# Decoder layer with a mixture of experts: the down product moved to the head of each expert step, the last expert rows stored and gathered at another place, and the attention's first step set amid the last shared group's drain

### What does this kernel compute?

```python
def _mlp(x, wg, wd, ng, nd):                      # every expert, and the shared one
    y = _bitlinear(x, wg, ng)                     # rms norm, rounding to 255 levels, ternary weights
    g, u = jnp.split(y, 2, axis=-1)
    return _bitlinear(jax.nn.silu(g) * u, wd, nd)
...
T = B * S                                         # 2048 tokens, 8 experts, top 2, I = 128
shared = _mlp(xf, sWg, sWd, sNg, sNd) * jax.nn.sigmoid(xf @ W_shared_gate)
...
C = min(int(1.5 * I), T // E)                     # 192 rows for each expert
xg = xpad[dispatch]
out = jax.vmap(_mlp)(xg, Wg, Wd, Ng, Nd)
routed = jnp.zeros((T + 1, H), xf.dtype).at[dispatch.reshape(-1)].add((wslot[..., None] * out).reshape(-1, H))[:T]
return (routed + shared).reshape(B, S, H)
...
x = x + _L0_attn_ref(_layernorm(x, axis=-1), ...)   # the experts
x = x + _L0_xattn_ref(_layernorm(x, axis=-1), ctx_2048, ...)
x = x + _L0_ffn_ref(_layernorm(x, axis=-1), ...)
```

### Which lines change?

In each expert step TensorE does the down product of group n - 2 first, ahead of the gate/up product of group n. VectorE multiplies its result out ahead of the gated product of group n (for the last expert group ahead of the hidden scales of group n - 1; in step 7 at the head of the step) and no longer at the end of the step. The loop has eight steps and no longer nine: the last shared group's hidden rows are copied back, multiplied by the down weights and put out inside the attention's steps -1 and 0. GpSimd starts the gathers after the fifth root and sets the other two roots between them; the last gather of pair 1 stands in step -1. VectorE waits for the gathers itself, where GpSimd waited before and passed it on.

```diff
--- before.py
+++ after.py
@@ -294,7 +294,6 @@
         sw_round = sem("sw_round")
         xg_in = [sem(f"xg_in{g}") for g in range(XG)]
         y_out = [sem(f"y_out{g}") for g in range(XG)]
-        y_here = sem("y_here")
         yg_in = [sem(f"yg_in{p}") for p in range(NT // 2)]
         fw_in, fwtot_ps, aw_in = sem("fw_in"), sem("fwtot_ps"), sem("aw_in")
         ctx_here = [sem("ctx_even"), sem("ctx_odd")]
@@ -510,23 +509,14 @@
                 nc.gpsimd.tensor_tensor(m2[:, n % 2, 2, :], m2[:, n % 2, 1, :], minus_half[:, 0:G],
                                         ALU.pow).then_inc(e_r, 1)
 
-            def gather(p):
-                for j in (2 * p, 2 * p + 1):
-                    for k in range(2):
-                        nc.gpsimd.indirect_dma_start(
-                            yg[:, k, j, :], None, y_dram,
-                            bass.IndirectOffsetOnAxis(ap=tok_slot[:, k, j:j + 1], axis=0)).then_inc(yg_in[p], 16)
-
-
-            for n in range(NGR):
-                square_root(n)
-            for g in range(XG):
-                pool.wait_ge(y_out[g], 16)
-            pool.wait_ge(choice_ready, 2)
-            gather(0)
-            gather(1)
-            pool.wait_ge(yg_in[0], 64)
-            pool.sem_inc(y_here, 1)
+            def gather(p, rows=range(4)):
+                for i in rows:
+                    k, j = i // 2, 2 * p + i % 2
+                    nc.gpsimd.indirect_dma_start(
+                        yg[:, k, j, :], None, y_dram,
+                        bass.IndirectOffsetOnAxis(ap=tok_slot[:, k, j:j + 1], axis=0)).then_inc(yg_in[p], 16)
+
+
 
             def centre_rows(n):
 
@@ -583,6 +573,18 @@
                 if ffn_pair(n + 2) is not None:
                     centre_rows(n + 2)
 
+            for n in range(NGR - 2):
+                square_root(n)
+            for g in range(XG):
+                pool.wait_ge(y_out[g], 16)
+            pool.wait_ge(choice_ready, 2)
+            gather(0, (0, 1))
+            square_root(NGR - 2)
+            gather(0, (2, 3))
+            gather(1, (0, 1))
+            square_root(NGR - 1)
+            gather(1, (2,))
+
             for p in range(-1, NP + 2):
                 ahead, here, _back, last = pairs_at(p)
                 if last is not None:
@@ -603,9 +605,8 @@
                     pool.wait_ge(a_var, ahead + 1)
                     v = bvar[:, ahead % 2]
                     nc.gpsimd.tensor_tensor(v[:, :, 1], v[:, :, 0], minus_half[:, 0:2], ALU.pow).then_inc(a_rstd, 1)
-                if p + 2 < NP:
-                    pool.wait_ge(yg_in[p + 2], 64)
-                    pool.sem_inc(y_here, 1)
+                if p == -1:
+                    gather(1, (3,))
                 if p + 3 < NP:
                     gather(p + 3)
                 if p == NP - 1:
@@ -856,12 +857,33 @@
             nc.vector.tensor_reduce(wscale[:, :, :], by_expert[:, :, :, :], AX.X, ALU.add).then_inc(wscale_done, 1)
 
 
+            def group_out(last):
+
+                shared, g, tiles, b = group_parts(last)
+                if not shared and g >= 2:
+                    dve.wait_ge(y_out[g - 2], 16)
+                for t in range(G):
+                    if t % 2 == 0:
+                        dve.wait_ge(e_dn, 2 * last + 1 + t // 2)
+                    src = bank[2 + t // 2][:, (t % 2) * H:(t % 2 + 1) * H]
+                    scale = m2[:, b, 8, t:t + 1]
+                    if shared:
+                        xt = x_sb[:, g * G + t, :]
+                        nc.vector.scalar_tensor_tensor(out=xt, in0=src, scalar=scale, in1=xt, op0=ALU.mult,
+                                                       op1=ALU.add).then_inc(e_out, 1)
+                    else:
+                        nc.vector.tensor_scalar(y_st[:, g % 2, t, :], src, scale, None,
+                                                ALU.mult).then_inc(e_out, 1)
+
             ahead_up(0)
             for m in GATE_UP_JOBS:
                 round_weights(m)
 
-            for n in range(NGR + 2):
+            LAST_EXPERT = FIRST + XG - 1
+            for n in range(NGR + 1):
                 ahead, here, back, last = groups_at(n)
+                if n == NGR:
+                    group_out(last)
                 if back is not None:
                     shared, g, tiles, b = group_parts(back)
                     s, u = m1[:, b], m2[:, b]
@@ -869,6 +891,8 @@
                     up_rms = mark(nc.vector.tensor_tensor(u[:, 4, :], u[:, 2, :], s[:, 5, :], ALU.mult))
                 if ahead is not None and n != 0:
                     ahead_rows(ahead)
+                if last == LAST_EXPERT:
+                    group_out(last)
                 if back is not None:
 
                     shared, g, tiles, b = group_parts(back)
@@ -892,6 +916,8 @@
                 if ahead is not None and n != 0:
                     ahead_scales(ahead)
                     ahead_up(ahead)
+                if last is not None and last != LAST_EXPERT and n != NGR:
+                    group_out(last)
                 if here is not None:
 
                     shared, g, tiles, b = group_parts(here)
@@ -927,23 +953,6 @@
                         clip_weights(m)
                 if n == 1:
                     clip_weights(DOWN_JOB)
-                if last is not None:
-
-                    shared, g, tiles, b = group_parts(last)
-                    if not shared and g >= 2:
-                        dve.wait_ge(y_out[g - 2], 16)
-                    for t in range(G):
-                        if t % 2 == 0:
-                            dve.wait_ge(e_dn, 2 * last + 1 + t // 2)
-                        src = bank[2 + t // 2][:, (t % 2) * H:(t % 2 + 1) * H]
-                        scale = m2[:, b, 8, t:t + 1]
-                        if shared:
-                            xt = x_sb[:, g * G + t, :]
-                            nc.vector.scalar_tensor_tensor(out=xt, in0=src, scalar=scale, in1=xt, op0=ALU.mult,
-                                                           op1=ALU.add).then_inc(e_out, 1)
-                        else:
-                            nc.vector.tensor_scalar(y_st[:, g % 2, t, :], src, scale, None,
-                                                    ALU.mult).then_inc(e_out, 1)
             link(nc.vector.memset(block_mean[:, :], 0.0))
             for half in range(2):
                 own = slice(half * L, half * L + L)
@@ -1041,7 +1050,7 @@
                                                    in1=gamma_sb[:, :], op0=ALU.subtract,
                                                    op1=ALU.mult).then_inc(a_h1, 1)
                 if ahead is not None:
-                    dve.wait_ge(y_here, ahead + 1)
+                    dve.wait_ge(yg_in[ahead], 64)
                     add_expert_rows(ahead, 0)
                 if p == NP - 1:
                     row_stats(0)
@@ -1113,6 +1122,8 @@
                     nc.vector.scalar_tensor_tensor(out=bvar[:, r, :, 2], in0=bmv[:, r, :, 0], scalar=-1.0,
                                                    in1=bvar[:, r, :, 1], op0=ALU.mult,
                                                    op1=ALU.mult).then_inc(a_nmr, 1)
+                if p == -1:
+                    group_out(NGR - 1)
                 if p - 1 in FFN_JOB_AT:
                     clip_weights(FFN_JOB_AT[p - 1])
                 if last is not None:
@@ -1200,7 +1211,13 @@
             whole_rows(0)
             rows_transposed(0)
             nc.scalar.activation(tst_act[:, 1:2], magic[:, 0:1], ACT.Silu, scale=0.0).then_inc(act_chain, 1)
-            for n in range(NGR + 2):
+            def hidden_transposed(n):
+                act.wait_ge(e_t2, n + 1)
+                free(act, e_dn, 2 * (n - 1))
+                nc.scalar.activation(hT[:, n % 2].rearrange("p t i -> p (t i)"), bank[6][:, :], ACT.Identity,
+                                     bias=magic[:, 1:2]).then_inc(e_hT, 1)
+
+            for n in range(NGR + 1):
                 ahead, here, back, _last = groups_at(n)
                 begun = list({0: GATE_UP_JOBS, 1: (DOWN_JOB,)}.get(n, ()))
                 if here is not None:
@@ -1235,12 +1252,8 @@
                     rows_transposed(ahead)
                 if begun:
                     less_magic(begun.pop(0))
-                if back is not None:
-                    b = back % 2
-                    act.wait_ge(e_t2, back + 1)
-                    free(act, e_dn, 2 * (back - 1))
-                    nc.scalar.activation(hT[:, b].rearrange("p t i -> p (t i)"), bank[6][:, :], ACT.Identity,
-                                         bias=magic[:, 1:2]).then_inc(e_hT, 1)
+                if back is not None and n != NGR:
+                    hidden_transposed(back)
                 for m in begun:
                     less_magic(m)
 
@@ -1355,6 +1368,8 @@
                         ins = nc.scalar.activation(xln[:, ahead % 2, b, :], x_sb[:, ahead * 2 + b, :], ACT.Identity,
                                                    bias=v[:, 2:3], scale=v[:, 1:2])
```

(41 more changed lines are left out.)

### What did one profiled run look like?

The page is one execution under the profiler, slowest core; times in us unless marked ns, Lnnn a source line. Parts: engine busy times, 40 slices in busy tenths (PEclk is TensorE's granted clock), DMA queues, the critical chain, the costliest instruction groups (busy, mean ns, idle before and its releaser), DMA issues.

```text
span 311.5 us, 4220 instructions
## 1 busy us (share of the span) xinstructions
PE 193.8 (62%) x1106; PEld 114.5 (37%) x1106; DVE 225.4 (72%) x635; ACT 224.5 (72%) x492; POOL 145.3 (47%) x263
## 2 busy tenths in 40 slices
PE   0861450553457642768978849848567768877853
PEld 0210440342335410454646426533224444434442
DVE  4668679938988786745797889972886896877622
ACT  1577976598887963478767967972557997989772
POOL 6550078110111157777546632483068678675330
PEclk9995565566776775557695885985987998979879
DMA  6999977660043123235456340000000000110011
GB/s 181 341 348 346 179 194 198 212 225 0 0 130 123 36 66 103 68 96 87 83 76 67 71 66 0 1 1 0 2 0 17 22 32 17 35 37 17 17 36 50
DMA packets 24775, 27.87 MB, mean 89 GB/s; under 512 B 3888, under 2 KB 21808, under 8 KB 24752
## 3 DMA queue, kind: packets, MB, share of 16 engines
q1 hardware_dynamic: 22640, 21.81, 23.4%
q0 software_dynamic: 2112, 5.79, 10.3%
HBM read 21.79 MB, written 5.80 MB: 89 GB/s over the span
## 4 chain that ended last, share of the span: by engine, by line
POOL 19%; DVE 18%; PE 18%; issue 15%; ACT 12%; SPq 10%; DMA 6%; POOLq 0%; DVEq 0%; ACTq 0%
POOL raw_region L516 5%; SPq L416 5%; PE bank L1494 4%; DMA x_sb<-in_x_dram 3%; SPq L417 3%; ACT work_region L1149 2%; PE bank L1528 2%; PE bank L1402 2%; DVE work_region L981 2%; ACT work_region L1219 2%; PE bank L1575 2%; ACT work_region L1258 2%; POOL work_region L552 2%; ACT work_region L1227 2%; DVE m L719 1%
## 5 line engine op out<-in xcount | busy, mean ns | idle before, releaser
L1494 PE MATMUL bank<-row_region,work_region 128*128 128x512 bf16 x128 | 37.7, 445 | 3.2 <-DVE work_region L981 3.1
L1402 PE MATMUL bank<-ident,work_region 128*128 128x128 f32 x56 | 15.2, 448 | 35.7 <-ACT work_region L1149 35.7
L516 POOL DMA_INDIRECT raw_region<-expert_rows,tok_slot x32 | 31.4, 980 | 11.8 <-issue 8.9
L1258 ACT ACTIVATE work_region<-bank,work_region 128x512 f32<-128x512 f32 x32 | 22.0, 687 | 18.1 <-PE bank L1494 9.7
L510 POOL TENSOR_TENSOR m<-m,minus_half 128x4 f32<-128x4 f32 x7 | 7.1, 1013 | 50.8 <-DVE m L919 50.8
L981 DVE TENSOR_TENSOR work_region<-bank,work_region 128x512 f32<-128x512 f32 x32 | 21.9, 689 | 10.3 <-ACT work_region L1258 9.6
L1528 PE MATMUL bank<-row_region,work_region 128*128 128x256 bf16 x128 | 20.0, 309 | 6.9 <-DVE work_region L992 4.5
L1402 PEld LDWEIGHTS bank<-ident,work_region 128*128 128x128 f32 x56 | 8.1, 203 | 41.4 <-ACT work_region L1149 41.4
L504 POOL DMA_INDIRECT work_region<-centred_rows,slot_tok x12 | 13.0, 1086 | 21.1 <-DVE slot_tok L835 17.8
L1494 PEld LDWEIGHTS bank<-row_region,work_region 128*128 128x128 bf16 x128 | 13.2, 112 | 23.8 <-issue 14.1
L1264 ACT ACTIVATE work_region<-work_region,magic 128x1024 f32<-128x1024 f32 x16 | 19.6, 1231 | 1.1 <-POOL work_region L573 1.1
(11 more groups left out here) (255 smaller groups left out, 605.7 us busy)
## 6 DMA issues: line engine op xcount, KB each, us to landing
digit_region<-in_L_ffn_w_dram SPq DMA_DIRECT2D x3, 1024.0 KB, 8.6
centred_rows<-row_region SPq DMA_DIRECT2D x1, 2080.0 KB, 15.8
x_sb<-in_x_dram SPq DMA_DIRECT2D x4, 512.0 KB, 8.0
digit_region<-in_x_by_feature_dram SPq DMA_DIRECT2D x4, 512.0 KB, 8.7
raw_region<-in_L_attn_Wg_dram SPq DMA_DIRECT2D x1, 2048.0 KB, 13.7
work_region<-in_ctx_dram SPq DMA_DIRECT2D x8, 256.0 KB, 2.8
out_dram<-work_region SPq DMA_DIRECT2D x16, 128.0 KB, 1.7
expert_rows<-raw_region SPq DMA_DIRECT2D x3, 512.0 KB, 3.1
```

Source lines behind the costliest of these rows:

```text
L516: nc.gpsimd.indirect_dma_start(yg[:, k, j, :], None, y_dram, bass.IndirectOffsetOnAxis(ap=tok_slot[:, k, j:j + 1], axis=0)).then_inc(yg_in ...
L1258: nc.scalar.activation(fsg[:, i, :], bank[2 * i][:, :], ACT.Silu, scale=fx[:, n % 2, 7, q:q + 1]).then_inc(f_sg, 1)
L1402: ins = nc.tensor.transpose(bank[4 + t // 2][:, c:c + P], qm[:, n % 2, t, k * P:(k + 1) * P], ident[:, :])
L1494: ins = nc.tensor.matmul(bank[2 * i + u][:, :], fqT[:, n % 2, q, k, :], up_q[u][:, k, i * HALF:(i + 1) * HALF], start=(k == 0), stop=(k == ...
```

### How long did it take before?

| | us |
|---|---|
| time before, median of 3 runs | 313.85 (312.84 to 316.43) |
| the profiled execution | 313.4 |
| its span from the first to the last instruction | 311.5 |
| VectorE busy in the span | 225.4 (72%) |
| ScalarE busy | 224.5 (72%) |
| TensorE busy (matmul) | 193.8 (62%) |
| GpSimd busy | 145.3 (47%) |
| granted TensorE clock, mean | 0.752 of full |
| chain that ended last: GpSimd / VectorE / TensorE / issue / ScalarE | 19% / 18% / 18% / 15% / 12% |

### What did the forecast say?

The prediction took each expert step to be bound by a ring through VectorE, ScalarE, VectorE and GpSimd. Terms 5.6 + 1.7 - 3.6 + 1 - 1.2 = +3.5 us gave 317.3 us, between 312.0 and 321.0.

### Faster or slower?

Run time went up by 1.6%.

| | before | after |
|---|---|---|
| time, median (lowest to highest), us | 314.71 (312.84 to 316.43) | 320.08 (318.94 to 321.46) |
| ratio after to before, 95% interval | | 1.0162 (1.0111 to 1.0213) |
| span of the profiled execution, us | 311.5 | 317.0 |
| busy in the span: PE / DVE / ACT / POOL, us | 193.8 / 225.4 / 224.5 / 145.3 | 193.2 / 225.4 / 222.8 / 145.7 |
| granted TensorE clock, mean | 0.752 | 0.741 |

The kernel became slower by 1.6%. The engines are busy for the same time, so the loss is in waits. Two instructions mark the way through both traces, up to the end of the span: the first VectorE multiply of each expert step (the head, L869 before, L891 after) and the GpSimd root of each attention pair (L605 before, L607 after). The figures are starts in us from the traces' timelines, and lengths between them.

A forecast was written before the change was run, and what follows sets the result against it.

The forecast's parts named there:

- the largest term: Expert steps n = 2 to 5: early output and late gate lengthen four steps, 4 x 1.4 = +5.6 us.
- the other side: Reordered steps keep the old pace, early work hiding in VectorE's idle time: about 309.5 us; faster by over 1%, chance 0.15.
- +1.4 us for each of four steps: Expert steps n = 2 to 5: about +1.0 us from late squares, some 0.3 us from the late gate.
- the mechanism named: Expert steps: 1.65 us of output ahead of hh start squares about 1.3 us later, 0.3 returns: about +1.0 a step.
- the delay of the gate: Expert steps: down product first makes ScalarE's gate 1.5 to 2 us later; some 0.3 us does not hide behind hn.
- the 1.65 us ahead of both scales: Step that outputs the last expert rows: the output multiplies precede both scales, for about the same price.
- +1.7 for step 6: Expert step n = 6, with little else in the ring: estimated +1.5 to +2 us, summed as 1.7.
- -3.6 for the last shared group's output: Before the first expert-row additions: output of 1.66 us after a wait of 1.94 leaves the way, -3.6 us.
- +1 forecast: Attention's first step: the last shared group's output comes back there, about +1 us beyond what the step hides.
- -1.2 forecast: GpSimd's wait for a landed gather, 1.39 us in one step, goes: -1.2 us.

### Why was the prediction right, and where its steps were wrong?

The forecast was 317.3 us, between 312.0 and 321.0, slower by over 1% as the likeliest; measured were 320.08 us against 314.71, a ratio of 1.0162 (1.0111 to 1.0213). Side and range held. The change in time was undersized (3.5 us forecast, 5.4 measured), and the mechanism of the largest term was put on the wrong engine. The time forecast for the other side, 309.5 us, does not come out of the prediction's own terms: 313.85 less 3.6 and 1.2, plus 1, is 310.0, and without the 1 it is 309.0.

A few words for what follows. A step lasts from the first VectorE multiply of one expert step (its head) to that of the next. ScalarE's part of a step is, in this order, the gate, the rounding of the hidden rows, the rounding of the next group's rows, and the squares of VectorE's second product; from the squares come the variance and the root with which the next step begins.

**The main cause.** The down product, placed ahead of the gate/up product, makes ScalarE's gate wait for work of the step before: hidden rows copied back, then the down product, then gate/up. In step 4 this chain ends 3.4 us after the step's head (0.9 in the same step before, where gate/up had begun ahead of the head), ScalarE stands idle for 3.23 us, and the expert step lasts 10.8 us and no longer 9.1. Steps 2 to 5 lose 5.95 us together, of which steps 2 to 4 lose 4.62. With both orders put back in steps 2 to 4 alone (down product last, output at the end), these steps had their old length to 0.01 us, and the kernel stood at 1.0016 (0.9976 to 1.0056) of the kernel before.

**Cost of the steps: size near, engine wrong.** The forecast of +1.4 us for each of four steps, 5.6 in all, met 5.95. For steps 2 to 4 that is luck, as the mechanism named was not the one at work. The prediction named VectorE: the 1.65 us of output ahead of its two products of the gated hidden rows would delay the squares, and the late gate would mostly hide behind that. It was the other way round. In step 4 VectorE's second product was ready 0.8 us before the squares began. With the output put back at the end of the step and the down product left first, step 4 kept its length (10.75 us), at a ratio of 1.014 (1.0069 to 1.0211). With the down product behind the gate/up product and the output left early, steps 2 to 4 fell to 10.0 us and the squares then waited 1.16 us for VectorE's second product, at a ratio of 1.0042 (1.0000 to 1.0085). So there are two rings, 10.7 and 10.0 us long, where the old one had 9.1, and the longer sets the step. The step of the argument that failed is the delay of the gate: it was taken as 1.5 to 2 us, and was 3.1 in step 3 (from 0.44 to 3.58 us after the head) and 2.5 in step 4 (from 0.89 to 3.43).

**That delay hangs on the granted clock.** In the changed kernel the down and gate/up products of step 3 ran at 0.50 of full speed and took 1.26 and 2.18 us. In the one trace where they ran at 1.00 in that step, that of the kernel with the output put back at the end, they took 0.82 and 1.29 us, the gate came 1.93 us after the head, and the step lasted 9.61 us: still longer than the old 9.07, but by 0.54 us and not by 1.83. That is one step of one trace. No kernel forced the clock, so how the 10.7 us would change with it in the changed kernel itself is not shown.

**Step 5: the named mechanism does act here.** In the step that puts out the last expert rows, the prediction had the 1.65 us ahead of both scales. With the down product behind gate/up, ScalarE's rounding of the hidden rows waited 1.73 us for these scales and the step lasted 10.84 us; in the changed kernel, with both orders in place, it lasted 10.65 (9.32 before).

**Step 6 and the drain: both terms too small.** Forecast were +1.7 for step 6 and -3.6 for the last shared group's output leaving the way to the first additions. Measured were +2.48 for step 6 and -5.40 for the stretch from the head of step 7 to the first root of the attention, or -2.9 net where -1.9 was expected. The two belong together, since an output moved from behind the head of step 7 to ahead of it.

**The attention's step 0: +1 forecast, +1.82 measured.** This is the length from the root of the first pair of tiles to that of the second. The last shared group's output waits 2.94 us for a down product that TensorE does only after the attention's phi product, and the next pair's additions stand behind it on VectorE: they start 5.43 us after the root of pair 0, where they started 1.51 after it before. Of these 3.92 us the old step hid 2.04, in which VectorE waited for TensorE anyway. A kernel with the step orders and gathers of before and only this merged drain showed the same 10.28 us.

**The gather wait: -1.2 forecast, -0.36 measured.** GpSimd's 1.39 us wait for a landed gather between the third and the fourth pair's root is gone, but GpSimd then waits 3.03 us for VectorE's variance, where it waited 2.24. A removed wait on an engine that waits again a few instructions later is worth only what does not come back there. No kernel put the gathers back alone, so what their earlier start is worth by itself is not shown.

**What no step named: the granted clock.** Up to the root of the fourth pair of tiles (pair 3) the profiled execution of the changed kernel has lost 4.1 us of its 5.5. Behind it the work is the same in both, and the lengths still differ: from pair 3 to 4 the changed kernel is 1.47 us shorter, from the last root to the end 3.01 longer. The eight transposes of 128x128 for a pair took about 1.91 us in some attention steps and 1.04 in others, in every trace, and which step gets which differs between the kernels. In the last full attention step the rows are, for the kernel before and then the one after (window and its length in us, busy time of TensorE, its weight loads, VectorE, ScalarE and GpSimd with counts, then the granted clock as a share of 2.4 GHz, the DMA share, GB/s):

```profile
199.00:208.00 9.00, 5.17 (x40) 3.60 (x38) 8.33 (x28) 7.35 (x21) 7.79 (x13) 1.00 0.01 2
```

```profile
200.00:210.00 10.00, 8.89 (x46) 5.74 (x42) 6.53 (x25) 6.39 (x19) 5.63 (x8) 0.66 0.00 2
```

Before, the stretch ran at 2.4 GHz throughout; after, at 1.2 GHz for most of it, although TensorE had been at the full level just ahead of it (1.00 from 192 to 200 us). The part behind the last root took 119.0 to 119.7 us in the changed kernel and in the four variants that undid parts of the change, and 116.7 in the one trace of the kernel before. Whether the kernel before is as quick there in its other executions no trace shows, so about 1.4 us net of the profiled difference stays open between the change and the draw of the clock.

### What carries over to other kernels?

In a software pipeline over several engines, the first instruction of a step must not wait for the last result of the step before: moving a product to the head to have it early also moves its wait to the head, and all that follows in program order on that engine, and on the engine that it feeds, pays. Here that was 1.7 us a step for a first gather that started 4.3 us earlier (108.74 against 112.99 us). When two orders are changed at once, undo each alone and both together: the longer ring hid the shorter one. The trace of the changed kernel held only a hint of it, the 0.8 us by which VectorE's second product was early: 10.76 less 0.8 is the 10.0 us that the steps took once the down product stood behind gate/up.

### What did the runs show of the hardware?

VectorE's additions of two SBUF operands lasted much longer beside an addition by GpSimd that reads SBUF too. Four of them took 1.67 us before (0.42 us each, at 120.24 us) and 3.29 us after, while GpSimd's 128x512 addition ran from 132.94 to 134.21. The last of the four, by the timeline of VectorE alone in that stretch of the kernel after:

```profile
132.40 2.11 DVE L969 SCALAR_TENSOR_TENSOR x_sb<-raw_region,tok_w,x_sb 128x256 f32<-128x256 f32 x1
134.43 0.41 DVE L1076 TENSOR_TENSOR work_region<-bank,work_region 128x256 f32<-128x256 f32 x1
```

It took 2.11 us and ended 0.3 us after GpSimd's. In the kernel before, a VectorE instruction of only 128x2 met the same addition:

```profile
129.77 1.75 DVE L1082 TENSOR_SCALAR work_region<-work_region 128x2 f32<-128x2 f32 x1
130.22 1.27 POOL L601 TENSOR_TENSOR x_sb<-x_sb,work_region 128x512 f32<-128x512 f32 x1
```

It took 1.75 us; the same line took 0.17 at 122.89 us. The Trainium skill, page "SBUF — State Buffer", section "SBUF: two separate sides", says that VectorE and GpSimd share one pair of ports as an exclusive lock: whichever instruction starts first has it to its end, and the other blocks. By that rule these lengths are blocked time and not slower work, and both traces agree in this: each long instruction ends within 0.3 us of GpSimd's end. They do not bear out that the first to start has it: VectorE's instructions were the long ones, although their recorded starts lie 0.54 and 0.45 us ahead of GpSimd's, whose addition took its usual 1.27 us. Since both kernels pay once in that step (1.6 us each), it is no part of the difference between them.
